# Causal mask of the row maxima on VectorE instead of TensorE, VectorE's program without a loop, and another order of the opening

## What was changed

The mask matmuls, their bf16 identity and their mask tile are taken out. VectorE treats every "max" unit in one way: one add-and-maximum instruction for each head of the unit. VectorE's part of the attention is written out for all sequences, the other engines keep the loop. In the opening, x and the context are loaded ahead of the weights, the gates and the bias come through ScalarE's own DMA queue, ScalarE normalises the first sequence before it copies the turned weights, and the two fills of the operands' tail rows are issued after the first stacks, with 1024-byte pieces instead of 256-byte ones.

```diff
@@ TensorE, "max"
                     for h in range(nh):
                         last = nc.tensor.matmul(
                             dst[:, h * w:(h + 1) * w], qs[0:STACK, gr, h0 + h, i * P:(i + 1) * P],
-                            ks[0:STACK, gr, h0 + h, 0:w], start=True, stop=nh == 1)
-                        if nh > 1:
-                            last = nc.tensor.matmul(dst[:, h * w + w - P:(h + 1) * w], identb[:, :], mask_qk[:, :],
-                                                    start=False, stop=True)
+                            ks[0:STACK, gr, h0 + h, 0:w], start=True, stop=True)
                     last.then_inc(max_filled, 1)
@@ VectorE, "max"
-                    if nh == 1:
-                        wait(dve, max_read, n - 1)
-                        wait_apart(dve, max_filled, n + 1, passed["dve"])
-                        nc.vector.tensor_tensor_reduce(
-                            masked[:, k % 2, 0:w], max_bank[max_at(gr, k)][:, 0:w], causal[:, T - w:T], 1.0, LOWEST,
-                            ALU.add, ALU.max, mx[:, gr % 2, h0, i:i + 1]).then_inc(max_read, 1)
-                        return
-                    wait(dve, max_filled, n + 1)
-                    nc.vector.tensor_reduce(mx[:, gr % 2, h0:h0 + nh, i], max_bank[max_at(gr, k)][
-                        :, 0:nh * w].rearrange("p (h w) -> p h w", h=nh), AX.X, ALU.max).then_inc(max_read, 1)
+                    wait(dve, max_read, n - 1)
+                    wait_apart(dve, max_filled, n + 1, passed["dve"])
+                    for h in range(nh):
+                        part = slice(h * w, (h + 1) * w)
+                        last = nc.vector.tensor_tensor_reduce(
+                            masked[:, (gr * NMAX + k) % 2, part], max_bank[max_at(gr, k)][:, part], causal[:, T - w:T],
+                            1.0, LOWEST, ALU.add, ALU.max, mx[:, gr % 2, h0 + h, i:i + 1])
+                    last.then_inc(max_read, 1)
@@ VectorE, the program
+    def rounds_apart(body):
+        for b in range(-1, BATCH + 2):
+            for p in steps(b):
+                body(b, p)
...
-            rounds(dve, piece)
+            rounds_apart(piece)
@@ SyncE, opening
-            load_weights("wq")
             load(0)
-            for n in ("wk", "wv", "wo"):
+            for n in ("wq", "wk", "wv", "wo"):
                 load_weights(n)
...
-            sp.wait_ge(tails_made, 6)
-            for n, to, first in (("q", qs, ROWS), ("k", ks, STACK)):
-                dst = to[first:P, :, :, :].rearrange("p g h (j c) -> p (g h j) c", c=P)
-                sp.dma_start(dst, tail_of[n][first:P, :].unsqueeze(1).broadcast_to(
-                    [P - first, GROUPS * GH * NT, P])).then_inc(tails, 16)
@@ SyncE, after the stack of keys of group 1 of sequence 0: the same fills, 512 columns at a time
+                        sp.wait_ge(tails_made, 6)
+                        for tail, full, first in (("q", qs, ROWS), ("k", ks, STACK)):
+                            dst = full[first:P, :, :, :].rearrange("p g h t -> p (g h) t")
+                            sp.dma_start(dst, tail_of[tail][first:P, :, :].rearrange("p j c -> p (j c)").unsqueeze(1)
+                                         .broadcast_to([P - first, GROUPS * GH, T])).then_inc(tails, 16)
@@ ScalarE, opening
+            act.dma_start(gates[:, 0:1], g["g_xattn"].partition_broadcast(P)).then_inc(gates_loaded, 16)
+            act.dma_start(gates[:, 1:2], g["g_ffn"].partition_broadcast(P)).then_inc(gates_loaded, 16)
+            act.dma_start(bo_rep[:, :], g["bo"].partition_broadcast(P)).then_inc(gates_loaded, 16)
             act.wait_ge(gates_loaded, 48)
             nc.scalar.activation(tanh_g[:, :], gates[:, :], ACT.Tanh).then_inc(tanh_done, 1)
+            piece(-1, ("ln1+", 0, 0))
+            piece(-1, ("ln1+", 0, 1))
             for n, (name, o) in enumerate(order):
                 act.wait_ge(turned, n + 1)
```

More of the change, by code:

```diff
@@ L173, in flamingo @@
         ident = sb(stack, "ident", [P, P], F32)
-        identb = sb(stack, "identb", [P, P], BF16)
         aff = sb(stack, "aff", [P, NT, BATCH * EXPERTS], F32)
@@ L186, in attention @@
     x, ctx_kv, out = g["x"], g["ctx_kv"], g["out"]
-    ident, identb, aff, tanh_g, passed = g["ident"], g["identb"], g["aff"], g["tanh_g"], g["passed"]
+    ident, aff, tanh_g, passed = g["ident"], g["aff"], g["tanh_g"], g["passed"]
     max_bank, sc_bank, pv_bank, job_bank = g["max_bank"], g["sc_bank"], g["pv_bank"], g["job_bank"]
     q_dram, k_dram, tok_dram = g["q_dram"], g["k_dram"], g["tok_dram"]
-    mask_qk = sb(ctx, "mask_qk", [P, P], BF16)
     causal = sb(ctx, "causal", [P, T], F32)
@@ L212, in attention @@
     ks = sb(ctx, "ks", [P, GROUPS, GH, T], BF16)
-    tail_of = {n: sb(ctx, f"{n}_tail", [P, P], BF16) for n in ("q", "k")}
+    tail_of = {n: sb(ctx, f"{n}_tail", [P, NT, P], BF16) for n in ("q", "k")}
     prob = sb(ctx, "prob", [P, 2, GH, PALL], F32)
@@ L245, in attention @@
     w_loaded = {n: sem(f"{n}_loaded") for n in ("wq", "wk", "wv", "wo", "gate_w")}
-    gates_loaded, consts, cast, turned, hi_taken, evac, tanh_done, bias_done, tails, tails_made = (
-        sem(n) for n in ("gates_loaded", "consts", "cast", "turned", "hi_taken", "evac", "tanh_done", "bias_done", "tails",
+    gates_loaded, consts, turned, hi_taken, evac, tanh_done, bias_done, tails, tails_made = (
+        sem(n) for n in ("gates_loaded", "consts", "turned", "hi_taken", "evac", "tanh_done", "bias_done", "tails",
                          "tails_made"))
     order = [(n, o) for n in ("wq", "wk", "wv", "wo") for o in range(NH2)]
-    CONSTS = 10
+    CONSTS = 8
     TAILS = 32
@@ L375, in piece @@
                         at += rows
+                    if n == "k" and gr == 1 and isinstance(b, int) and b == 0:
+                        sp.wait_ge(tails_made, 6)
[3 more added lines that the diff above has]
+                                         .broadcast_to([P - first, GROUPS * GH, T])).then_inc(tails, 16)
                 elif kind == "mrow":
@@ L395, in load_weights @@
                 sp.dma_start(w_raw[n][:, :, :], g[n].rearrange("(o p) i -> p o i", p=P)).then_inc(w_loaded[n], 16)
-            load_weights("wq")
             load(0)
-            for n in ("wk", "wv", "wo"):
+            for n in ("wq", "wk", "wv", "wo"):
                 load_weights(n)
             sp.dma_start(gw_raw[:, :], g["gate_w"]).then_inc(w_loaded["gate_w"], 16)
-            sp.dma_start(bo_rep[:, :], g["bo"].partition_broadcast(P)).then_inc(gates_loaded, 16)
-            sp.dma_start(gates[:, 0:1], g["g_xattn"].partition_broadcast(P)).then_inc(gates_loaded, 16)
-            sp.dma_start(gates[:, 1:2], g["g_ffn"].partition_broadcast(P)).then_inc(gates_loaded, 16)
-            sp.wait_ge(tails_made, 6)
-            for n, to, first in (("q", qs, ROWS), ("k", ks, STACK)):
-                dst = to[first:P, :, :, :].rearrange("p g h (j c) -> p (g h j) c", c=P)
-                sp.dma_start(dst, tail_of[n][first:P, :].unsqueeze(1).broadcast_to(
-                    [P - first, GROUPS * GH * NT, P])).then_inc(tails, 16)
             rounds(sp, piece)
@@ L433, in _ @@
             pe.wait_ge(evac, n + 1)
-            pe.wait_ge(cast, 1)
             def piece(body, p):
@@ L553, in _ @@
         def _(act):
[L554 to L567, removed]
             def piece(body, p):
@@ L637, in piece, with later @@
                     nc.scalar.activation(lexp[:, :, :], logit[:, :, :], ACT.Exp).then_inc(lexp_done, 1)
-            rounds(act, piece)
+            act.dma_start(gates[:, 0:1], g["g_xattn"].partition_broadcast(P)).then_inc(gates_loaded, 16)
+            act.dma_start(gates[:, 1:2], g["g_ffn"].partition_broadcast(P)).then_inc(gates_loaded, 16)
+            act.dma_start(bo_rep[:, :], g["bo"].partition_broadcast(P)).then_inc(gates_loaded, 16)
+            act.wait_ge(gates_loaded, 48)
+            nc.scalar.activation(tanh_g[:, :], gates[:, :], ACT.Tanh).then_inc(tanh_done, 1)
+            piece(-1, ("ln1+", 0, 0))
+            piece(-1, ("ln1+", 0, 1))
+            for n, (name, o) in enumerate(order):
+                act.wait_ge(turned, n + 1)
+                for i in range(NH2):
+                    dst, src = turned_weights(name, o, i, 0, job_bank[n % 2])
+                    last = nc.scalar.activation(dst, src, ACT.Copy)
+                last.then_inc(hi_taken, 1)
+            n = len(order)
+            act.wait_ge(turned, n + 1)
+            act.wait_ge(evac, n)
+            nc.scalar.activation(gwT[:, :, 0:EXPERTS], job_bank[n % 2][:, 0:NH2 * EXPERTS].rearrange(
+                "p (i c) -> p i c", i=NH2), ACT.Copy).then_inc(evac, 1)
+            def later(body, p):
+                if p[0] == "ln1+" and isinstance(p[1], int) and p[1] == 0:
+                    return
+                piece(body, p)
+            rounds(act, later)
         @block.vector
@@ L668, in piece @@
                     n = count(b, GROUPS * NMAX, gr * NMAX + k)
-                    if nh == 1:
```

(45 more changed lines are left out.)

## What the kernel has to compute

```python
q, k, v = layernorm(x) @ Wq.T, context @ Wk.T, context @ Wv.T      # 16 heads of 16
scores  = where(causal, q @ k.T * 0.25, -inf)                       # (16, 16, 512, 1601)
x       = x + tanh(g_xattn) * (softmax(scores) @ v @ Wo.T + bo)
# experts, on layernorm(x)
gating, idx = top_k(softmax(logits).T, 128)
h       = silu(x_in @ w_gate.T) * (x_in @ w_up.T)
x       = x + tanh(g_ffn) * scatter_add(gating * (h @ w_down.T))
```

## Baseline

| | before |
|---|---|
| median of 3 runs | 1915.38 us (1913.03 to 1917.52) |
| profiled execution: its time, its span | 1915.71 us, 1913.9 us |
| busy over the span: TensorE, VectorE, ScalarE, GpSimd | 1782.3, 1055.4, 928.1, 929.5 us |
| 345 to 445 us (in the loop): TensorE, VectorE, ScalarE, GpSimd busy; matmuls | 98.06, 79.46, 68.55, 75.95 us; 941 |
| 140 to 245 us (105 us, straight code): TensorE, VectorE busy; matmuls | 102.74, 81.11 us; 989 |
| DMA engines' busy share, 345 to 445 us | 0.75 |
| granted TensorE clock, 30 to 60 us / 345 to 445 us | 0.77 / 1.00 of full speed |
| first matmul of a "max" unit; last | 53.4 us; 804.8 us |
| mask matmuls (line 457) in 345 to 745 us | 267 |
| weight load of "max" waits for a maximum of VectorE, 345 to 745 us | 20.1 us (line 673) and 15.8 us (line 678) |

### One profiled run, no edit

One profiled execution on the slowest core, in us unless ns is written; L12 is line 12 of the kernel. 1 busy time (PEld: TensorE's weight loads), 2 busy tenths in 40 slices (PEclk: granted clock), 3 DMA queues, 4 the chain that ended last, 5 costly groups with the idle time before them and its releaser, 6 DMA issues.

```text
span 1913.9 us, 41403 instructions
## 1 busy us (share of the span) xinstructions
PE 1782.3 (93%) x13414; PEld 1051.3 (55%) x13414; DVE 1055.4 (55%) x2649; ACT 928.1 (48%) x1812; POOL 929.5 (49%) x1028
## 2 busy tenths in 40 slices
PE   3799999999999999954899999999999999999997
PEld 1455555555555555521456566565656565656565
DVE  2677777777777777737643434434334434343431
ACT  2366666666666666633343334434333434343332
POOL 4467777777777777444234242423232423333322
PEclk9899999999999999977999999999999999999999
DMA  6767777777777777438464664545636545455221
GB/s 149 170 167 167 186 186 187 185 186 185 185 188 185 187 186 167 116 95 213 89 115 83 129 116 85 102 84 106 129 62 129 103 86 100 89 92 84 49 34 23
DMA packets 411290, 247.70 MB, mean 129 GB/s; under 512 B 293271, under 2 KB 392735, under 8 KB 411167
## 3 DMA queue, kind: packets, MB, share of 16 engines
q1 hardware_dynamic: 386591, 212.53, 47.7%
q0 software_dynamic: 24576, 33.57, 10.8%
HBM read 118.63 MB, written 58.72 MB: 93 GB/s over the span
## 4 chain that ended last, share of the span: by engine, by line
PE 50%; DVE 2%; SPq 1%; DMA 1%; POOL 1%; ACT 0%; issue 0%; POOLq 0%
PE bank L1099 11%; PE bank L1101 11%; PE bank L1100 11%; PE bank L1116 6%; PE bank L1117 6%; PE bank L1115 6%; SPq L1026 1%; DMA gate_raw<-in_L_ffn_w_gate 1%; DVE h L1217 0%; DVE h L1220 0%; ACT h L1145 0%; SPq L1005 0%; DVE top_at L1167 0%; POOL gate_nat L1044 0%; POOL up_nat L1044 0%
## 5 line engine op out<-in xcount | busy, mean ns | idle before, releaser
L1065 POOL DMA_INDIRECT out<-y,row_now x128 | 201.8, 1577 | 604.9 <-ACT y L1152 579.9
L583 ACT ACTIVATE prob<-bank 128x512 f32<-128x512 f32 x640 | 365.6, 596 | 168.6 <-PE bank L476 100.1
L1217 DVE TENSOR_TENSOR h<-bank,silu 128x512 f32<-128x512 f32 x256 | 176.4, 689 | 395.2 <-PE bank L1101 269.5
L1145 ACT ACTIVATE h<-h 128x512 bf16<-128x512 f32 x256 | 161.1, 629 | 347.2 <-DVE h L1217 347.2
L673 DVE CUSTOM_DVE_ANT_0 masked<-bank,causal 128x384 bf16<-128x384 f32 (+1 forms) x512 | 299.8, 617 | 52.7 <-PE bank L453 50.3
L453 PE MATMUL bank<-ks,qs 96*128 96x128 bf16 (+3 forms) x1024 | 276.6, 306 | 21.9 <-DMA ks<-k_parts 12.5
L1115 PE MATMUL bank<-downT,h 128*128 128x256 bf16 x1024 | 279.1, 273 | 0.0
L1116 PE MATMUL bank<-downT,h 128*128 128x256 bf16 x1024 | 279.1, 273 | 0.0
L1117 PE MATMUL bank<-downT,h 128*128 128x256 bf16 x1024 | 279.1, 273 | 0.0
L1220 DVE TENSOR_TENSOR h<-h 128x512 bf16<-128x512 f32 x256 | 177.2, 692 | 179.4 <-ACT h L1145 179.4
L1099 PE MATMUL bank<-tokT,gateT 128*128 128x512 bf16 x512 | 194.8, 381 | 33.7 <-DMA tokT<-rows 28.9
(11 more groups left out here) (147 smaller groups left out, 2920.0 us busy)
## 6 DMA issues: line engine op xcount, KB each, us to landing
q_parts<-q_sb SPq DMA_DIRECT2D x64, 192.0 KB, 2.9
k_parts<-k_sb SPq DMA_DIRECT2D x64, 192.0 KB, 3.5
qs<-q_parts SPq DMA_DIRECT2D x64, 192.0 KB, 3.0
ks<-k_parts SPq DMA_DIRECT2D x64, 192.0 KB, 3.2
x_t<-in_x SPq DMA_DIRECT2D x16, 512.0 KB, 3.9
ctx_t<-in_ctx SPq DMA_DIRECT2D x16, 512.0 KB, 4.9
qs<-q_parts SPq DMA_DIRECT2D x64, 128.0 KB, 2.9
ks<-k_parts SPq DMA_DIRECT2D x64, 128.0 KB, 3.2
```

Source lines behind the costliest of these rows:

```text
L583: nc.scalar.activation(prob[:, gr % 2, h0:h0 + nh, POFF[tiles[0]]:POFF[tiles[0]] + w], sc_bank[SC_BANK[k]][:, 0:nh * w].rearrange("p (h w) ...
L1065: nc.gpsimd.indirect_dma_start(out_rows, bass.IndirectOffsetOnAxis(ap=row_now[:, par, c, s:s + 1], axis=0), y[:, c % 2, s, :], None, compu ...
```

## Forecast, written ahead of the run

TensorE, busy 98.06 of 100 us in the attention loop, was taken to set the pace. From 1915.4 us, 21 us for the masks and 8 us for the opening came off, giving 1886 us, range 1874 to 1902 us.

## Timing with the edit

Run time stayed within half a per cent, down by 0.4%.

The kernel after takes 1906.97 us (median of 9 runs, 1905.62 to 1913.4) against 1915.44 us (median of 9 runs on the same chips): the ratio is 0.996, 95% interval 0.9951 to 0.9969. That is 8.5 us faster, where 29 us were forecast. The profiled execution has a span of 1903.9 us, 10.0 us less than before.

What follows compares the result with a forecast made beforehand.

Steps and rivals of the forecast that it cites:

- the mask swap: Attention: mask matmuls leave TensorE, VectorE takes short masked maxima instead of full reductions; 21 us gained.
- the opening: Start of the kernel: earlier normalising lets the first projection start near 20.5 us instead of 28.65; 8 us gained.
- VectorE's missing loop: VectorE's attention code written out: nothing counted, as straight code ran 9.42 matmuls per us and the loop 9.41.
- the price of an instruction: VectorE's masked maximum in attention: 0.20 us for a head of 128 columns, 0.34 us for one of 256.
- a quarter of the 28 us of mask matmuls: Attention: of 28 us for 512 mask matmuls, a quarter returns as TensorE waits for maxima, leaving 21 us gained.
- the whole chain behind it moves: Opening: everything after the first projection starts 8 us earlier.
- The way to a slower time: Attention: 512 short maxima not overlapping accumulator reads cost VectorE some 5 us a sequence; time near 1935 us; slower 0.05.

## Looking back

### Why the prediction was wrong

The forecast took 21 us for the mask swap, 8 us for the opening and nothing for VectorE's missing loop off the time before, which gave 1886 us. Measured: 1907 us. The first and the third term were wrong; the opening was sized rightly where it arises and then lost in part.

**The mask swap: 21 us forecast, none measured in the steady part.** This is the step that failed, and the main cause of the outcome. The mask matmuls taken away had run in time that TensorE spends waiting, and what their absence did give, VectorE's longer maxima took back. The forecast took TensorE, busy 98 of 100 us, as the pace-setter throughout, so that three quarters of the time of the removed matmuls would be saved. With both halves of the swap undone (opening and written-out program kept) a sequence took 47.75 us, with the swap 47.74 us. The swap is two effects of the same size against each other:
- Taking the 32 mask matmuls of a sequence away, with VectorE's work left as it was (a kernel that leaves the mask of these blocks out), gave 0.39 us of their 1.8 us (47.75 to 47.36 us). In the place of the rest came longer waits of the weight loads, in 400 us 5.2 us more for ScalarE's exponentials and 6.0 us more for VectorE's maxima. Even with VectorE made light (every maximum over 128 columns a head, busy 54 of 100 us) they were worth only 0.43 us (47.53 to 47.10), and the weight loads of the scores waited 22.3 us instead of 10.2 in 400 us for ScalarE's exponentials. "98 busy" was no proof of a full stream.
- VectorE's head-by-head maxima took 0.21 us for 128 columns and 0.34 for 256, as forecast (0.20, 0.34), so the price of an instruction was right. Kept together with the mask matmuls they lengthened the sequence by 0.32 us (47.75 to 48.07), and without them by 0.38 us (47.36 to 47.74), through banks that come free later.

Outside the steady part the swap moved little. Sequences 2 to 4, in which the pipeline is still settling, took 140.8 us with it and 142.9 us with both halves undone (142.7 before), so it gained 2 us there. In the last sequence it lost 1.6 us (42.2 for 40.6 us from its start to the last "max" matmul; 40.6 undone). There TensorE's granted clock fell for 3.4 us to 0.50 of full speed in the kernel after and not with the swap undone. Three us as far into the sequence, after and then undone:

```profile
776.00:779.00 3.00, 3.00 (x17) 1.00 (x16) 1.27 (x5) 0.98 (x4) 1.90 (x1) 0.50 0.10 22
```

```profile
781.00:784.00 3.00, 3.00 (x32) 1.01 (x26) 1.84 (x8) 1.71 (x4) 1.77 (x1) 1.00 0.04 13
```

With the longer maxima alone, mask matmuls kept and no such fall, the last sequence took 41.05 us. So the clock goes with most of this loss; no run separates the two.

As a whole, the kernel with the swap undone took 1910.5 us, 5.3 us less than before on its chip, where the change took 8.5 us less. The 3 us between them are not in the steady part: in the two profiles 2.1 us arise in sequences 2 to 4 and 1.9 us in the first sequence, and 1.6 us go back in the last. The first sequence varied by as much with the swap in place (40.9 and 43.3 us in two kernels that run the same instructions there), so its part can't be put down to the masks.

The forecast granted a quarter of the 28 us of mask matmuls to waits. Three quarters and more went there on TensorE's side, and VectorE's side took what was left.

**VectorE's loop: nothing forecast, 0.33 us a sequence measured, and far more held off.** The forecast compared the straight code of the first sequences with the loop by matmuls per us (9.42 and 9.41). That stretch was no pure test of VectorE's loop: all engines run straight there, and the period of the pipeline was still settling. With VectorE written out, the new opening and the old mask scheme a sequence went from 48.08 to 47.75 us. Over the eleven sequences from the 5th start to the 16th that is 3.1 us, of the 3.6 us that the steady part gained in the kernel after. That the missing loop is the cause follows from what else is alike there; the old loop was not run with the new opening. What I did not think of at all: the change makes the loop's body longer. With the change otherwise whole and VectorE's loop put back, the kernel took 1965.7 us, 50 us slower than before, with a wait of VectorE of 4.9 us at the head of each turn and 53.44 us a sequence. The two parts of the change can't be judged apart: the mask swap is only bearable because the loop is gone.

**The opening: 8 us forecast, 9.0 us at the first "max" matmul, about 5 to 7 us kept.** The start of the first projection was forecast at 20.5 us and was at 20.22 us, held by the weight copies as foreseen. But "the whole chain behind it moves" failed one sequence later: the second sequence starts 7.4 us earlier than before in the kernel after, and 5.1 us earlier (87.6 for 92.7 us) in the profile with the mask swap undone. Two things in the traces go with it. The two fills of the operands' tail rows, 1 MB, are now issued just ahead of the second sequence's transposes, whose issue took 7.25 us instead of 3.64, and TensorE waited 2.4 us for them. And TensorE's granted clock rose from 0.50 to 1.00 only 3.9 us earlier than before (59.1 for 63.0 us; before it fell once more for 3.4 us): 14.7 us of the first sequence ran at the lower clock after, 13.0 us before. With VectorE's loop put back, which changes nothing up to there, it was 20.1 us, and the second sequence started at 87.6 us instead of 85.3, so the gain kept isn't one number. The share of the fills was not tested by moving them alone.

**The way to a slower time** that the forecast named was short maxima that do not overlap with their accumulator reads. They do: the next maximum starts with the read of the one before. The real way to a slower time was the loop.

In the profiled execution 7.4 us were gained up to the second sequence, 1.9 us in sequences 2 to 4 and 3.6 us in the steady part; of these only the 1.9 us come from the masks. 1.6 us were lost in the last sequence and 1.3 us behind it. That makes the 10.0 us by which the span is shorter. The medians are 8.5 us apart; the profiled execution was the fastest of the nine. What stays open is the share of the clock and of the fills in the first sequence, and which of the waits for ScalarE would have to go for TensorE to fill its stream; the number of score banks was not varied.

### What to carry to other kernels

A busy share of 98% on an engine whose instructions overlap doesn't say that work taken from it is time saved: ask, at the place where it is taken, what the engine would wait for next, and how far behind that is. Here 1.8 us of matmuls were worth 0.4 us, because a second and a third engine stood within half a microsecond behind. Price what the other engine pays in the same way, by the bank or buffer that it holds longer, and remember that adding instructions to a loop body can cost far more than the instructions do.

### What the runs showed of the hardware

A hardware loop on VectorE with 228 instructions a turn, waits and register work included, came round without a visible wait. One with 296 waited at the first instruction of each turn, 4.9 us on average (34.0 us in 7 turns), with 103 packets on the instruction queue instead of 50. The Trainium skill, "Runtime: NRT & Kernel Launch", section "Instruction fetch mechanics", says that most engines hold two blocks of 256 instructions and fetch in sequence, and that a taken branch to a target outside these two waits until it is fetched by DMA. The trace agrees with it by the wait of 4.9 us and by the extra packets, two of which fall into the wait from 445 to 450 us; where the limit lies between 228 and 296 no run here shows.

Writing the program out also took the register arithmetic from VectorE's queue: 169 instructions a sequence instead of 228 with the same work. The sequence was 0.33 us shorter; whether by these instructions or by something else that the loop brings was not tested.

In the looped kernel TensorE was busy 1.80 of the 5 us in which VectorE stood still, and its granted clock in the 7 us behind was 0.51 of full speed (about the lower level, 1.2 GHz), against 1.00 before. The sequence was 5.7 us longer than written out, with 4.9 us of VectorE standing still.
